# A six-part change to a fused six-layer kernel: joined attention weights, a six-slot ring, bias in the tiles, signs in the router

**Profiler page.** One profiled execution on the slowest core, in us unless ns is written; L12 is line 12 of the kernel. 1 busy time (PEld: TensorE's weight loads), 2 busy tenths in 40 slices (PEclk: granted clock), 3 DMA queues, 4 the chain that ended last, 5 costly groups with the idle time before them and its releaser, 6 DMA issues. The chain is left out here.

```text
span 1517.7 us, 41010 instructions
## 1 busy us (share of the span) xinstructions
PE 1192.2 (79%) x13450; PEld 869.1 (57%) x13450; DVE 1023.9 (67%) x2922; ACT 823.7 (54%) x2124; POOL 450.0 (30%) x480
## 2 busy tenths in 40 slices
PE   5899999998699528999999965966892165999950
PEld 2688888886345417988888842522572033766630
DVE  5699999997656777975544537333657976666636
ACT  6688888885588535854444413411646025666520
POOL 0555555552300000013333210200020037677740
PEclk9999999999899758999999965977995569999975
DMA  3433333332000274001111148298005312233328
GB/s 95 99 78 81 77 81 81 79 79 72 1 1 0 80 294 194 2 16 51 51 51 49 42 149 261 66 350 269 25 1 213 139 35 63 79 105 102 103 71 274
DMA packets 111807, 150.27 MB, mean 99 GB/s; under 512 B 13625, under 2 KB 96962, under 8 KB 111682
## 3 DMA queue, kind: packets, MB, share of 16 engines
q1 hardware_dynamic: 95730, 112.80, 23.8%
q0 software_dynamic: 11328, 30.95, 6.7%
q10 hardware_dynamic: 4624, 4.85, 1.0%
HBM read 126.80 MB, written 21.76 MB: 98 GB/s over the span
## 5 line engine op out<-in xcount | busy, mean ns | idle before, releaser
L1266 ACT ACTIVATE mixture_and_attentions_h<-ps,mixture_and_attentions_b 128x128 f32<-128x128 f32 x440 | 125.6, 373 | 126.2 <-PE ps L1218 124.9
L1218 PE MATMUL ps<-xture_and_attentions_m_w 128*128 128x128 f16 x1872 | 155.7, 219 | 1.8 <-DVE xture_and_attentions_m_w L1296 1.8
L1218 PEld LDWEIGHTS ps<-xture_and_attentions_m_w 128*128 x1872 | 129.1, 98 | 36.2 <-issue 2.6
L1540 POOL DMA_INDIRECT tage_second_mixture_rows<-n_rows,e_second_mixture_r_token x79 | 90.2, 1141 | 140.5 <-SPq L1371 116.7
L641 POOL TENSOR_TENSOR ads_and_recurrence_ctx_s<-ads_and_recurrence_ctx_c,ads_and_recurrence_ctx_s 128x512 f16<-128x512 f32 x64 | 74.2, 1160 | 177.6 <-ACT ads_and_recurrence_ctx_s L570 177.6
L1304 DVE TENSOR_SCALAR ixture_and_attentions_hs<-mixture_and_attentions_h 128x512 f16<-128x512 f32 x110 | 47.2, 429 | 112.7 <-PE ps L1237 97.6
L590 ACT ACTIVATE ads_and_recurrence_probs<-ps,s_and_recurrence_neg_max 128x257 f32<-128x257 f32 x256 | 117.7, 480 | 1.1 <-DVE s_and_recurrence_neg_max L672 1.1
L1236 PE MATMUL ps<-xture_and_attentions_m_w,ixture_and_attentions_hs 128*128 x312 | 117.5, 379 | 0.2 <-DVE xture_and_attentions_m_w L1315 0.2
L1335 POOL DMA_INDIRECT ture_and_attentions_rows<-n_rows,e_and_attentions_r_token x39 | 38.8, 994 | 261.2 <-SPq L1173 162.7
L1421 PE MATMUL ps<-stage_second_mixture_m_w,stage_second_mixture_x_s 128*128 x474 | 92.3, 332 | 2.1 <-issue 1.9
L1544 POOL DMA_INDIRECT y_rows<-stage_second_mixture_y,ge_second_mixture_r_dest x79 | 77.6, 982 | 39.4 <-issue 21.6
(11 more groups left out here) (395 smaller groups left out, 3325.4 us busy)
## 6 DMA issues: line engine op xcount, KB each, us to landing
ads_and_recurrence_ctx_t<-in_ctx_t SPq DMA_DIRECT2D x64, 257.0 KB, 2.7
e_and_attentions_b_ctx_t<-in_ctx_t SPq DMA_DIRECT2D x14, 1028.0 KB, 9.2
ure_and_attentions_b_ctx<-in_ctx SPq DMA_DIRECT2D x28, 512.0 KB, 7.8
xture_and_attentions_m_w<-in_m_w SPq DMA_DIRECT2D x2, 5632.0 KB, 37.3
ds_and_recurrence_mask_i<-in_mask SPq DMA_DIRECT2D x256, 32.1 KB, 1.7
stage_second_mixture_c_y<-y_rows SPq DMA_DIRECT2D x16, 512.0 KB, 4.9
stage_second_mixture_m_w<-in_m_w SPq DMA_DIRECT2D x2, 3840.0 KB, 20.5
xture_and_attentions_m_w<-in_m_w SPq DMA_DIRECT2D x1, 5120.0 KB, 16.6
```

Source lines behind the costliest of these rows:

```text
L1218: last = pe.matmul(ps[:, UB + 2 * (u % 2) + f // PER, (f % PER) * P:(f % PER + 1) * P], slots.of(e, c, at, P), a[:, c, :], start=(n == 0), ...
L1266: last = act.activation(h32[n][:, at:at + P], ps[:, UB + 2 * (u % 2) + n, at:at + P], ACT.Silu, scale=1 / (WS * NS), bias=b1[:, bass.ds(e ...
L1540: pool.indirect_dma_start(rows[s % R][:, :], None, k.n_rows, bass.IndirectOffsetOnAxis(ap=r.token[:, s:s + 1], axis=0)).then_inc(k.t_rows[ ...
```

**Timings so far.**

- median of 3 runs: 1519.82 us (1518.86 to 1523.01)
- profiled execution, its own time: 1519.53 us
- span of its instructions: 1517.7 us
- mean granted PE clock: 0.885 of full speed
- busy: PE, DVE, ACT, POOL: 1192.2, 1023.9, 823.7, 450.0 us
- transfers: 150.27 MB, 99 GB/s over the span

**Reference program.**

```
x = x + xattn0(ln(x), ctx, ctx, mask)     # 16 heads, keys and values from ctx (64 x 257 x 256)
x = x + recurrence(ln(x))                 # gated scan over the 32 tokens
x = x + moe0(ln(x))                       # 8 experts of 1024, 2 chosen, biases b1 and b2, and 0.1 x a shared expert
x = x + xattn1(ln(x), ctx, ctx)           # one head: q = query @ wq + bq, k = key @ wk + bk, v = value @ wv + bv
x = x + attn(ln(x))                       # one head, causal, over the 32 tokens
x = x + moe1(ln(x))                       # 16 experts of 192, 4 chosen in groups, and a shared expert

xattn1: scores = einsum('bqd,bkd->bqk', q, k) / 16;  out = einsum('bqk,bkd->bqd', softmax(scores), v)
moe0:   y = einsum('tef,efh->teh', silu(x @ W1 + b1), W2) + b2;   out = einsum('te,teh->th', cw, y) + 0.1 * shared
```

**Modification.** What it does, part by part:

1. **Joined weights.** PE multiplies `wq` and `wk` (and the biases with them) in fp32 while the first combine runs (`join`). The product is split into high and low parts in the boundary (`joined`), which then projects straight to `qp_t`: 3 units a group (5 before), all in half precision.
2. **Ring and combine.** The ring has 6 slots (5 before). ACTq fetches only batch 0, once the combine's load 13 has landed; SP issues batches 1 to 5 in the boundary. The weights are loaded in the combine behind its load 3. The combine has 8 buffers (4 before), waits for pairs of loads, and stores the output from ACTq (from SPq before).
3. **Bias in the tiles.** `b2` is broadcast to 128 partitions by one load (1.2 MB, into `k.n`) and added by DVE in the first mixture's tiles, addressed by a register that holds the tile's expert. ACT's copy of half a result goes; DVE makes both passes. The shared expert's bias is 16 further DVE instructions (`shared_bias`). The bias work in the combine goes.
4. **Signs in the router.** `hot_hi` goes. ACT writes `side`, the sign of column number minus slot number, one column wider; halved differences of neighbouring columns of the product give what the one-hot product gave. 8 buffers in place of 4.
5. **Second mixture's tiles.** The high part of the hidden values is made by DVE for the shared tiles too (ACT before). Rows come in a ring of 48 in batches of 6, 44 gathers go out ahead of the first scatter, and results leave through 12 buffers.
6. Semaphores are merged and renamed.

```diff
 # boundary
+        pieces += b.joined
+        to_split = len(b.split) + (1 if b.joined else 0)
...
 # route
-                    pe.matmul(ps[:, SB, kk * NTL:(kk + 1) * NTL], hot_lo[u % 4][:, :], hot_hi[u % 4][:, :], start=(t == 0), stop=(t == NT - 1)).then_inc(k.m_placed.sem, 1)
+                    pe.wait_ge(k.m_side.sem, k.m_side.at(u + 1))
+                    pe.matmul(ps[:, SB, kk * NTS:(kk + 1) * NTS], hot_lo[u % AHEAD][:, :], side[u % AHEAD][:, :], start=(t == 0), stop=(t == NT - 1)).then_inc(k.m_placed.sem, 1)
...
+                    act.wait_ge(k.m_placed.sem, k.m_placed.at(u - AHEAD + 1))
+                    act.activation(side[u % AHEAD][:, :], iota_h[:, 0:NTS], ACT.Sign, bias=hi_f[:, kk, t:t + 1]).then_inc(k.m_side.sem, 1)
+            act.wait_ge(k.m_placed.sem, k.m_placed.at(NT * K))
+            act.activation(halves[:, :, :].rearrange("p k n -> p (k n)"), ps[:, SB, 0:K * NTS], ACT.Copy, scale=0.5).then_inc(k.m_halved.sem, 1)
...
-                    dve.tensor_scalar(hot_hi[u % 4][:, :], iota_h[:, 0:NTL], hi_f[:, kk, t:t + 1], None, ALU.is_equal).then_inc(k.m_onehot.sem, 1)
...
+            dve.tensor_tensor(held[:, :, :], halves[:, :, 1:NTS], halves[:, :, 0:NTL], ALU.subtract).then_inc(k.m_chain.sem, 1)
...
 # first_tiles
-                act.activation(y[s % 2], ps[:, YB + u % 2, 0:D], ACT.Copy, scale=1 / (WS * HS)).then_inc(k.t_gated.sem, 1)
...
+            sp.wait_ge(k.t_up.sem, k.t_up.at(2 * NT))
+            sp.dma_start(b2, k.dram["m0_b2"]).then_inc(k.m_bias.sem, 16)
...
+                dve.scalar_tensor_tensor(y[s % 2], ps[:, YB + u % 2, D:2 * D], 1 / (WS * HS), b2[:, bass.ds(routed.of(s) * D, D)], ALU.mult, ALU.add).then_inc(k.t_gated.sem, 1)
                 dve.wait_ge(k.t_gated.sem, k.t_gated.at(s + 1))
-                dve.scalar_tensor_tensor(y[s % 2], ps[:, YB + u % 2, D:2 * D], 1 / (WS * HS), y[s % 2], ALU.mult, ALU.add).then_inc(k.t_ycopied.sem, 1)
+                dve.scalar_tensor_tensor(y[s % 2], ps[:, YB + u % 2, 0:D], 1 / (WS * HS), y[s % 2], ALU.mult, ALU.add).then_inc(k.t_ycopied.sem, 1)
+                routed.done(s)
+            def shared_bias(t):
+                dve.wait_ge(k.t_ycopied.sem, k.t_ycopied.at(t + 1))
+                dve.scalar_tensor_tensor(k.x[:, t, :], b2[:, mix.E * D:(mix.E + 1) * D], mix.shared_weight, k.x[:, t, :], ALU.mult, ALU.add)
...
 # second_tiles
-    R = 32
+    BATCH = 6
+    R, Y = 8 * BATCH, 12
...
-            def high(u):
-                act.wait_ge(k.t_gated.sem, k.t_gated.at(u + 1))
-                act.wait_ge(k.t_flip.sem, k.t_flip.at(u - 2))
-                act.activation(hs[u % 3][:, 0:I1], h32[u % 3][:, :], ACT.Copy).then_inc(k.t_high.sem, 1)
...
                     multiply(u + 3)
-                    if u + 3 >= NT:
-                        high(u + 3)
+                    high(u + 3)
                     low(u + 3)
...
-                while gathered < min(R - 4 + (mix.tiles - R + 4) * (s + 1) // (mix.tiles - 12), mix.tiles):
+                while gathered < min(R - 4 + (mix.tiles - R + 4) * (s + 1) // (mix.tiles - 20), mix.tiles):
...
 # combine
+    K, AT = mix.K, 8
...
             for t in range(NT):
-                sp.wait_ge(k.g_added.sem, k.g_added.at(t - 3))
-                sp.dma_start(y[t % 4][:, :, :], chosen[t]).then_inc(k.g_load[t % 4].sem, 16)
-                if out is not None and t >= 4:
-                    store(t - 4)
+                sp.wait_ge(k.g_added.sem, k.g_added.at(t - AT + 1))
+                sp.dma_start(y[t % AT][:, :, :], chosen[t]).then_inc(k.g_load[t // 2 % 4].sem, 16)
+                if first is not None and t == 3:
+                    first(sp)
+
+        @block.scalar
+        def _(act):
+            if fetch is not None:
+                act.wait_ge(*loaded(NT - 4))
+                fetch(act)
...
 # Ring
-    SLOTS = 5
+    SLOTS = 6
...
 # single_attention
     def fetch_first(act):
-        for n in range(2):
-            ring.fetch_turned(act, n)
-            ring.fetch_rows(act, n)
+        ring.fetch_turned(act, 0)
+        ring.fetch_rows(act, 0)
...
+    def join(pe):
+
+        pe.wait_ge(k.plain_loaded.sem, k.plain_loaded.at(len(names)))
+        for c in range(C):
+            columns = slice(c * P, (c + 1) * P)
+            for q in range(C):
+                pe.matmul(ps[:, WB + c, 0:D], wq_t[:, q, columns], wk_t[:, q, :], start=(q == 0), stop=(q == C - 1))
...
-                last = pe.matmul(ps[:, 4 + u % 4, :], k.w["L1_xattn_wk_t"][:, c, m * P:(m + 1) * P], q_t[:, c, group(g)], start=(c == 0), stop=(c == C - 1))
...
+            products = [(w, x, c) for w, x in three(qb, (k.n_h, k.n_l)) for c in range(C)]
+            for n, (w, x, c) in enumerate(products):
+                last = pe.matmul(ps[:, 4 + u % 4, t:t + 1], x[:, c, g * TG + t * P:g * TG + (t + 1) * P], w[:, c:c + 1], start=(n == 0), stop=(n == len(products) - 1))
...
-            for m in range(C):
-                take_group(k, act, g, m, 5 * g + m, q_t, ACT.Identity, 1 / (WS * NS), k.w["L1_xattn_bq"])
+            for m in range(C):
+                take_group(k, act, g, m, 3 * g + m, qp_t, ACT.Identity, scale / (WS * NS), qk_bias)
```

More of the change, by code:

```diff
@@ L138, in _ @@
             dve.memset(k.eps[:, :], EPS / NS ** 2)
+    for g in range(G):
+        k.x_rows[g].base += 1
 def stage_weights(k, ctx, plain, split):
@@ L152, with __init__ @@
 class Boundary:
-    def __init__(self, weights, produce=None, project=None, take=None, fetch=None, prepare=None, rows=False, units=0):
+    def __init__(self, weights, produce=None, project=None, take=None, fetch=None, prepare=None, rows=False, units=0, joined=None):
         self.plain, self.split = weights
@@ L280, in _ @@
                     split_high(q)
+                if b.columns and s == 3:
+                    b.columns(act)
                 if b.take and s >= 4:
@@ L722, in _ @@
                 own(B // 2 - 1, 1)
+    for p in range(2):
+        k.ctx_t_loaded[p].base += B // 2
     return after_attention(k, o_t, k.w["L0_xattn_wout_t"])
@@ L1379, in loads @@
         def loads(batch):
-            return sum(min(4, mix.tiles - 4 * n) for n in range(batch % 8, batch + 1, 8))
+            return sum(min(BATCH, mix.tiles - BATCH * n) for n in range(batch % 8, batch + 1, 8))
         def source(u):
@@ L1551, in _ @@
                 scatter(s)
[L1552 to L1553 removed]
+            for b in range(Y):
+                pool.wait_ge(k.t_stored[b].sem, k.t_stored[b].at((mix.tiles + Y - 1 - b) // Y))
     for s in (k.t_up, k.t_act, k.t_gated, k.t_high, k.t_low, k.t_flip, k.t_hcopied, k.t_down, k.t_ycopied):
@@ L1781, in project, with columns @@
+    combine_with(load, fetch_first, join)
+    k.plain_loaded.base += len(names)
+    pieces = [(ps[:, WB + c, 0:D], qk[0][:, c, :], qk[1][:, c, :]) for c in range(C)] + [(ps[:, VB, 0:C], qb[0][:, :], qb[1][:, :])]
+    def columns(act):
+        act.activation(qk_bias[:, 0, :], ps[:, BB, 0:C + 1], ACT.Copy, scale=scale).then_inc(k.split_high.sem, 1)
     def project(pe, g, part):
```

247 lines of the change are left out of this document (108 added, 139 removed).

**Forecast.** No engine was taken to bound the whole span; phases follow one another, each with its own bound. Terms -4.1 - 38.6 - 8.5 - 13.3 - 6.1 = -70.6 from 1519.5 gave 1449 us, range 1433 to 1468.

**Effect.** Faster: a run takes 5.0% less time than it did.

The changed kernel takes 1444.95 us (median of 4 runs, 1442.67 to 1446.59); beside it the kernel before had 1520.92. The ratio is 0.950, with a 95% interval of 0.948 to 0.952: faster by 76 us. The prediction was 1449, with a range of 1433 to 1468. The profiled execution spans 1440.9 us, 76.8 less than before.

What follows compares the result with a forecast made beforehand.

Steps and rivals of the forecast that it cites:

- Combine, boundary, attention: First combine, boundary and single attention, priced as one stream of transfers: 169.4 us now, end at +130.8, so -38.6 us.
- ring's start: In the first combine: ScalarE issues batch 0 once load 13 has landed, so the ring starts at +16.3 us.
- hole: In the attention's transfers: a gap of 2.1 us, as batch 6's rows wait until 59.7 and its first part ends at 57.6.
- the short matmuls: In the boundary: 24 added a group, half precision, taken at 0.04 to 0.11 us, 1 us a group beyond cover, 4 us.
- Tiles of the second mixture: Second mixture's tiles: GpSimd's queue sets the end, its 13.56 us of idle time goes, 218.3 against 231.6 us, -13.3.
- there are 12 casts, so 12 x 1.22 = 14.6: Second mixture's tiles: a gather meeting VectorE's 1.49 us cast lasts 2.17 rather than 0.95 us; 14.6 us in all.
- The rival of 1434: Second mixture's tiles: GpSimd not held up at all, casts falling beside its idle parts; 14.6 us less, 1434; chance 0.09.
- The rule of the Trainium skill: Second mixture's tiles: the 16 copies moved to VectorE would lock GpSimd 0.26 us each, some 4 us more (1453); left out.
- The routers: First and second router: ScalarE makes one of VectorE's two tiles, 0.37 us a step falls to 0.22; -4.1 and -8.5 us.
- Tiles of the first mixture: First mixture's tiles: VectorE's wait of 2.62 us a tile for TensorE covers its added pass of 0.42; 0 us.
- The rival that ends slower: First mixture's routed tiles: VectorE falls behind, a tile of 5.51 us takes up to 11.0; +215, 1664 us; chance 0.03.
- Last combine: Last combine: with eight buffers one first transfer, then VectorE's 25.7 us whole; 34.1 against 40.2 us, -6.1, bounds 0 and -8.

**Why the prediction was right, and where it was not.**

- **Combine, boundary, attention: right.** The steps came within 2.6 us each: combine 20.3 to 20.6 (18), ring's start at +16.7 (16.3), boundary 33.5 (34), hole 3.0 (2.1), together 132.3 (130.8), 134.1 in the median of the runs with this part unedited. The combine was 2 us longer because six loads of weights stand between its loads 3 and 4, and VectorE waits there for the load behind them:

```profile
903.22 7.21 DVE L1640 SCALAR_TENSOR_TENSOR x_sb<-xture_and_attentions_c_y,xture_and_attentions_r_w,x_sb 128x256 f32<-128x256 f32 x18 [3.09 <-DMA xture_and_attentions_c_y<-y_rows]
```

  That the boundary's length shows in full, and the sixth slot with it, was argued in the prediction and is shown by two runs (12.1 us more of boundary gave 11.6, one slot less 7.2). The prediction took the short matmuls "at 0.04 to 0.11" from no row, 1 us a group beyond cover; the 24 of a group took 0.75 us in all.
- **Tiles of the second mixture: right in mechanism, wrong in size.** The idle time of 13.56 us in front of the first scatter went as forecast; undoing the buffers cost 12.6. The step that failed is "there are 12 casts, so 12 x 1.22 = 14.6": the hold was carried over as a price of the cast. It is the rest of a period after two whole gathers. The shorter period, to which the prediction gave nothing "since the end is GpSimd's", cut it to 0.26 a cast: 12 x 0.96 = 11.5 us of hold forecast too much, and undoing it cost 10.6. (Summed over the trace, held gathers lost 13.2 us before, eleven of them, and 3.4 after.) The prediction took GpSimd's queue before as full from its first scatter on; it waited three more times for results near its end, 3.0 us in all. The rival of 1434, in which GpSimd isn't held up at all, was nearer to this stage than the forecast.
- **The rule of the Trainium skill** ("SBUF — State Buffer", section "Who interferes with whom", on the port that GpSimd shares with VectorE) that would have added 4 us for the moved copies: the trace doesn't bear it out for the copies. The hold of 0.26 is all the cast's (the period less two gathers). One of the 44 gathers begins under a copy and takes 0.94 us; in the run with 28 gathers ahead one begins 0.03 us into a copy and takes 0.95, like one alone. Whether this copy runs in a two-port mode no run shows. For the casts the rule agrees, as long as the gather comes second. By the section whichever of the two comes first shuts the other out; here the measurement says otherwise, since a gather that was under way did not lengthen the cast (1.49 us at 1202.16, as elsewhere).
- **The routers: right in kind, short in size.** I took 0.22 a step, the pace of VectorE. In the first router that was so, and why it fell 0.7 us short stays open. In the second ScalarE's sign set 0.253: 64 x 0.03 = 1.9 of the 2.0 us that were missed there, and the run in which GpSimd helped gave 1.8 back.
- **Tiles of the first mixture: right.** The cover was real: 1.3 us more a tile cost 0.1. The rival that ends slower had the right place, and its point of decision was right too, 1.8 to 2.2 us being left as cover; its price of 11.0 a tile was wrong. With VectorE as the bound a tile took 7.5 to 7.8 us and TensorE kept its clock (0.97).
- **Last combine: short by 1.2.** The first pair came as forecast (VectorE's first addition 6.1 us after the stage's start, 5.8 forecast). VectorE then waited three times for loads, 0.8 us in all, which the prediction put at nothing, and its 64 additions took 26.1 us (25.7). The tail was no longer than before. No run undoes the eight buffers, so what each part of this stage's change gave is argued only.

**What to carry to other kernels.**

A stall behind a periodic instruction of another engine need not be a fixed price: where a queue of equal instructions runs against a loop, count how many whole ones fit into the loop's period, because the rest is lost and changes with the loop. (Here that is shown for two in a period, at three periods.) When a change turns a resource from half idle to full, as the DMA engines here, price the whole stretch as one stream (bytes over the rate, start, holes and tail), since the parts that made it continuous have no price of their own. Idle time of an engine is cover only up to its amount, which a few added instructions measure directly.

**What the runs showed of the hardware.**

GpSimd's gather, 0.95 us alone, lasted 1.21, 1.87 and 2.17 us next to the same 1.49 us VectorE instruction, by when it began: it ended 0.81 or 0.82 us after that instruction did, in 166 of 167 cases. The VectorE instruction kept its 1.48 to 1.49 us when a gather was under way at its start. TensorE had a granted clock of 0.97 over a stretch in which it waited 1.5 us on average, 2.0 at most, in tiles of 7.5 to 7.8 us. ScalarE took 0.253 us from one 128 x 80 half-precision sign to the next and 0.22 for 128 x 40, and VectorE 0.225 for 128 x 128 half-precision comparisons.
